# Row vectors spread by GpSimd instead of TensorE, a six-step scan with one matrix, and transposes of the lower 16 bits

## The chip, the cores and the metric

The kernel runs on 8 cores of one Trainium2 chip, each with its own 16 of the 128 channels. The cores exchange nothing. The metric is the device time of the slowest core in microseconds (us). Each core has five engines that run their instructions in order and wait for one another through semaphores: TensorE (PE in the profile; its weight loads are PEld), VectorE (DVE), ScalarE (ACT), GpSimd (POOL) and the queue of SyncE (SP), which here issues DMAs only. POOL also issues the DMAs of the weights.

## The reference, cut to what matters

```
K = 2 Re sum_n Ct[h,n] exp(dtA[h,n] * l)            # 128 channels, 64 modes, l < 2048
y = causal convolution of x with K, + x*D, masked to a length per channel row
q, s = dynamic_quant(y as bf16 * inv_gate), and again with inv_up     # 8-bit integers, one scale a row
gate, up = (q @ w_gate.T)*s*s_gate, (q @ w_up.T)*s*s_up               # 2048 -> 1024
h = clip(silu(gate)*up, -10, 10) as bf16 ; qi, si = dynamic_quant(h * inv_inter)
out = x + (qi @ w_down.T)*si*s_down                                   # 1024 -> 2048
```

`inv_gate`, `inv_up`, `s_gate`, `s_up`, `inv_inter` and `s_down` are row vectors. They multiply along the free axis, so each must stand in all 128 partitions.

## The kernel before, in words

A core takes its 16 channels in 4 groups of 4 (`GROUPS`, `CPG`). A group is 128 rows (4 channels x 32 batch items) of 2048 positions.

**Parameters and tables.** DVE, POOL and ACT raise the modes to powers and build the convolution kernel K and the tables `d` (`make_d`, POOL) for each group. `high_c` (ACT) and `low_c` (POOL or DVE) split a table into a high and a low 16-bit part, `turn_b` (PE) transposes it, `turned_b` (ACT) copies it out of PSUM. `high_part` (ACT) and `low_part` (POOL) split the input in the same way; POOL's `low_part` frees the slot for SP's next load of x.

**Convolution.** The 2048 positions are 8 blocks of 256. `states(g)` (PE) makes what each block adds to the 64 modes, 7 states a channel. A scan then carries the states on: `double(g, n)` (PE) multiplies states by a power of the mode matrices and adds them further on, `high_states` (ACT) and `low_states` (DVE) take the result out of PSUM as two 16-bit parts, and the next step needs both. Before, there are three doubling steps with shifts of 1, 2 and 4 states, over 192, 160 and 96 columns, and each step has its own matrix, which `rotation(g, j)` builds (two operations of 128x512, on POOL or DVE). `within` and `from_states` (PE, together `convolve`) then give y, `y_rows` (ACT) copies it out.

**Feed-forward.** For group i: `turn_y` (PE), `scaled`, `largest`, `scale`, `rounded_gate` (DVE) and `rounded_up` (POOL) quantize. The sum with 1.5*2^23 leaves the integer in the low bits of a float32. `rounded` (ACT) subtracts the constant and writes bf16 integers, `turn_q` (PE) transposes these, `turned_q` (ACT) copies them out, `gate_up` (PE) multiplies. `gate`, `up`, `inner` (DVE), `silu` (ACT), `rounded_inner` (DVE and ACT), `turn_inner`, `down` (PE) and `result` (DVE) follow.

**Order.** It is written out by hand for each engine. The feed-forward of group i-1 and of group i-2 stands between the convolutions of group i and i+1; the scan of group i+1 stands between the four `gate_up` pieces of group i-1.

**Row vectors, before.** SP loads 18 rows of 512 (`rows_t`), PE spreads each to 128 partitions with a matmul by a selection column (`spread`, L1580, 18 calls of two float32 passes) and ACT copies each out of PSUM (L774, 18 copies). `rotation` is L611 on POOL and L1172 on DVE, `double` L1440, `rounded` L741, `high_states` L720, `low_states` L1117.

Of the kernel before, what the change touches and what calls it, by code (L numbers as in the profile page):

```python
# [6 lines left out]
F32 = mybir.dt.float32  # L7
BF16 = mybir.dt.bfloat16
F16 = mybir.dt.float16
I32 = mybir.dt.int32  # L10
# [30 lines left out]
NPOW = 11  # L41
# [3 lines left out]
ROWS = 18  # L45
SPREAD_AT = (4, 2, 12)
# [10 lines left out]
def program(nc, x_tok, x_conv, lens, params, d_row, w_gate, s_gate, w_up, s_up, w_down, s_down, inv_gate, inv_up,  # L57
            inv_inter, out):
    ctx = ExitStack()
    with ctx:  # L60
# [26 lines left out]
        pick = sb("pick", [ROWS, ROWS], F32)  # L87
# [6 lines left out]
        lam16 = sb("lam16", [P, 2, STEPS, H, 2], F16)  # L94
# [5 lines left out]
        lam0 = sb("lam0", [P, 2, 2, CPG, 2, MODES], F16)  # L100
# [8 lines left out]
        q_up = xs[:, 1, :].bitcast(BF16)[:, 0:L]  # L109
        q_of = (q_gate[:, :], q_up)  # L110
# [9 lines left out]

        def hidden(m):

            room = xs[:, 1 if m == GROUPS - 1 else 0, :]
            return (room[:, 0:INNER], room[:, INNER:L], room[:, INNER:INNER + INNER // 2].bitcast(BF16),
                    room[:, INNER + INNER // 2:L].bitcast(BF16))
# [8 lines left out]
        def early(n, dt):  # L134
# [6 lines left out]
        lam1 = early(2 * 2 * CPG * 2 * MODES, F16).rearrange("p (s v c f n) -> p s v c f n", s=2, v=2, c=CPG, f=2)  # L141
# [4 lines left out]
                  lam0[:, :, :, :, :, :].rearrange("p a b c d e -> p (a b c d e)").bitcast(F32))  # L146
# [5 lines left out]
        lam_of = [lam1 if g == 1 else lam0[:, :, :, :, :, :] for g in range(GROUPS)]  # L152
# [26 lines left out]
        def scratch(*shape):  # L179
# [5 lines left out]
            if len(shape) == 3:  # L185
# [22 lines left out]
        rows_t = tab_t[:, :, :, :].rearrange("p a b c -> p (a b c)").bitcast(F32)[0:ROWS, 0:512]  # L208

        row_of = [inv_gu[:, g, 512 * n:512 * n + 512] for g in range(2) for n in range(4)]  # L210
        row_of += [row[:, 512 * n:512 * n + 512] for row in (sw_g, sw_u, inv_i) for n in range(2)]
        row_of += [sw_d[:, 512 * n:512 * n + 512] for n in range(4)]
# [1494 lines left out]
```

## Time and profile before

| | before |
|---|---|
| time, median of 3 runs (lowest to highest) | 226.75 us (225.43 to 226.95) |
| the profiled execution, own time | 225.21 us |
| its span, slowest core | 222.9 us |
| PE, DVE, ACT, POOL busy | 191.1, 173.2, 99.6, 105.7 us |
| span of the eight cores | 217.7 to 222.9 us |

The span goes from the first to the last instruction of a core; the execution's own time is 2.3 us longer. All times in the rows are microseconds from the start of the span of the slowest core. Busy time is no measure of the bound by itself: PE's time before 42 us is to a large part `spread`, which nothing but PE and ACT waits for.

### The profile page before, as it was taken

The page shows a single profiled execution, that of the slowest core. Times are in us where ns is not written, and L with a number is a line of the kernel's source. Part 1 is how long each engine was busy: PE and PEld are TensorE (multiplying, and loading weights), DVE is VectorE, ACT ScalarE, POOL GpSimd, SP SyncE. Part 2 cuts the span into 40 slices and gives each one's busy share as a digit, 9 for nine tenths or more (in the row PEclk, how much of TensorE's full clock was granted, in tenths as well). Part 3 has the DMA queues.
Part 4 walks back from the last instruction along what each step waited for, and adds up shares of the span by engine and source line. Part 5 has one row for each costly group of instructions (what it writes and reads, how often), then busy time and mean ns, then how long its engine had stood idle before and what let it go on. Part 6 is the DMA issues. An engine that isn't in the chain of part 4 may idle for free.

```text
span 222.9 us, 3226 instructions; the slowest of 8 cores (217.7 to 222.9 us)
## 1 busy us (share of the span) xinstructions
PE 191.1 (86%) x1191; PEld 108.8 (49%) x1191; DVE 173.2 (78%) x318; ACT 99.6 (45%) x145; POOL 105.7 (47%) x124
## 2 busy tenths in 40 slices
PE   0199999995865899999929599999999999999992
PEld 0043423544743778765507436565674454444451
DVE  6930999969899979999996469773839997818843
ACT  2036663236721477888615914538190039430300
POOL 8343876997894029992590361851000002000392
PEclk9999999999696999999988969999999999999998
DMA  3999995110289999999999862670000258000054
GB/s 32 149 234 177 203 162 96 44 50 4 43 142 167 249 180 148 208 151 130 186 204 204 168 186 97 141 234 4 3 0 0 97 146 325 1 3 0 0 219 157
DMA packets 16372, 27.56 MB, mean 124 GB/s; under 512 B 1620, under 2 KB 5972, under 8 KB 16102
## 3 DMA queue, kind: packets, MB, share of 16 engines
q0 software_dynamic: 5312, 12.58, 36.0%
q1 hardware_dynamic: 11046, 14.79, 23.6%
q8 instruction: 9, 0.15, 0.2%
q14 instruction: 5, 0.04, 0.1%
HBM read 35.73 MB, written 4.22 MB: 179 GB/s over the span
## 4 chain that ended last, share of the span: by engine, by line
PE 48%; DVE 26%; issue 8%; ACT 8%; POOL 3%; DMA 3%; SPq 1%; DVEq 0%; ACTq 0%; POOLq 0%
PE mm_ps L1534 6%; PE y_ps L1534 6%; PE tp_ps L1580 5%; PE mm_ps L1580 5%; PE s_ps L1580 5%; DVE amax L1191 4%; DVE xs L1184 3%; DMA tab_t<-s_down 3%; PE y_ps L1463 3%; PE s_ps L1566 3%; PE y_ps L1476 3%; ACT qT L746 3%; DVE wd L1172 2%; ACT y L728 2%; POOL u L497 2%
## 5 line engine op out<-in xcount | busy, mean ns | idle before, releaser
L1534 PE MATMUL y_ps<-wu,qT 128*128 128x512 bf16 x128 | 28.6, 379 | 0.0
L1534 PE MATMUL mm_ps<-wg,qT 128*128 128x512 bf16 x128 | 28.6, 379 | 0.0
L625 POOL TENSOR_SCALAR xs<-xs,rs 128x2048 f32<-128x2048 f32 x4 | 7.9, 1980 | 41.8 <-DVE rs L1200 41.8
L497 POOL TENSOR_TENSOR u<-x_stage,u 128x512 f16<-128x512 f32 x8 | 9.7, 1223 | 33.5 <-ACT u L687 33.5
L1184 DVE TENSOR_TENSOR xs<-tp_ps,inv_gu 128x1024 f32<-128x1024 bf16 x16 | 18.6, 1215 | 7.7 <-PE tp_ps L1493 7.7
L1580 PE MATMUL tp_ps<-tab_t,pick 18*128 18x512 f32 x12 | 11.1, 1077 | 10.3 <-DMA tab_t<-s_down 10.3
L1534 PEld LDWEIGHTS mm_ps<-wg,qT 128*128 128x128 bf16 x128 | 12.3, 98 | 13.9
L1534 PEld LDWEIGHTS y_ps<-wu,qT 128*128 128x128 bf16 x128 | 12.3, 98 | 13.7
L728 ACT ACTIVATE y<-y_ps 128x512 bf16<-128x512 f32 x16 | 9.5, 596 | 20.9 <-PE y_ps L1476 20.8
L1191 DVE TENSOR_REDUCE amax<-xs 128x1 f32<-128x2048 f32 x8 | 18.2, 2277 | 0.1
L611 POOL TENSOR_TENSOR lam<-i,lam 128x512 f16<-128x512 f16 x16 | 18.1, 1157 | 0.0
L678 POOL TENSOR_TENSOR inv_gu<-xo,inv_gu 128x512 f32<-128x512 f32 x4 | 5.0, 1267 | 24.4 <-DVE xo L1269 24.4
L1566 PE MATMUL mm_ps<-wd,tab_t 128*128 128x512 bf16 (+1 forms) x56 | 13.7, 400 | 2.7 <-DMA wd<-w_down 2.7
L1463 PE MATMUL y_ps<-u,tab_t 128*128 128x512 f16 x36 | 11.0, 420 | 5.1 <-DVE xs L1219 4.4
L1440 PE MATMUL s_ps<-xst,lam 128*128 128x192 f16 (+2 forms) x108 | 9.7, 247 | 6.3 <-DVE xst L1117 6.2
L741 ACT ACTIVATE q_gate<-xs 128x1024 bf16<-128x1024 f32 x8 | 8.0, 1049 | 12.2 <-DVE xs L1205 12.2
L720 ACT ACTIVATE xst<-s_ps,sign 128x768 f16<-128x768 f32 (+3 forms) x12 | 7.9, 658 | 11.6 <-PE s_ps L1440 7.7
L1440 PEld LDWEIGHTS s_ps<-xst,lam 128*128 128x128 f16 x108 | 8.3, 107 | 8.9 <-issue 4.8
L746 ACT ACTIVATE qT<-tp_ps 128x1024 bf16<-128x1024 bf16 x12 | 11.6, 1021 | 1.3 <-PE tp_ps L1516 1.3
L1219 DVE SCALAR_TENSOR_TENSOR xs<-y_ps,sc,sw_u 128x512 f32<-128x512 f32 x8 | 6.0, 745 | 8.0 <-PE y_ps L1534 8.0
L687 ACT ACTIVATE u<-x_stage 128x512 f16<-128x512 f32 x8 | 4.8, 629 | 15.0 <-DMA x_stage<-x_conv 15.0
L1580 PEld LDWEIGHTS tp_ps<-tab_t,pick 18*128 18x128 f32 x12 | 3.6, 321 | 15.3 <-issue 14.0
(261 smaller groups left out, 449.0 us busy)
## 6 DMA issues: line engine op xcount, KB each, us to landing
wg<-w_gate POOLq DMA_DIRECT2D x4, 1024.0 KB, 17.6
wu<-w_up POOLq DMA_DIRECT2D x4, 1024.0 KB, 26.8
wd<-w_down POOLq DMA_DIRECT2D x4, 1024.0 KB, 25.8
x_stage<-x_conv SPq DMA_DIRECT2D x10, 256.0 KB, 11.7
inv_gu<-x_tok SPq DMA_DIRECT2D x2, 1024.0 KB, 7.3
out<-inv_gu SPq DMA_DIRECT2D x7, 256.0 KB, 2.5
qT<-x_conv SPq DMA_DIRECT2D x6, 256.0 KB, 13.6
tab_t<-kpad SPq DMA_DIRECT2D x3, 512.0 KB, 6.1
```

What stands on the lines that cost most here:

```text
L497: pool.tensor_tensor(out=u_of[g][:, c, 1, :], in0=x_slots[slot_of(n)], in1=u_of[g][:, c, 0, :], op=ALU.subtract).then_inc(u_lo, 1)
L611: pool.tensor_tensor(out=lam_of[g][:, j % 2, v, :, :, :].rearrange("p c f n -> p (c f) n"), in0=i64[:, :].unsqueeze(1).to_broadcast([P, 2 ...
L728: act.activation(y[:, :, c, :], y_ps[:, c % 2, :].rearrange("p (i b) -> p i b", b=B), ACT.Copy, scale=1.0 / KSCALE).then_inc(y_ready, 1)
L741: act.activation(q_of[g][:, part], xs[:, g, part], ACT.Copy, bias=-ROUND).then_inc(q_ready, 1)
L746: act.activation(qT[:, n // 2, 8 * (n % 2):8 * (n % 2) + 8, :].rearrange("p k t -> p (k t)"), qT_ps[i][n], ACT.Copy).then_inc(qT_sb, 1)
L1184: last = dve.tensor_tensor(out=xs[:, g, part], in0=tp_ps[:, half, :], in1=inv_gu[:, g, part], op=ALU.mult)
L1191: dve.tensor_reduce(amax[:, g:g + 1], xs[:, g, :], axis=AX.X, op=ALU.max, apply_absolute_value=True).then_inc(amax_ready, 1)
L1440: last = pe.matmul(s_of[g][:, c, B * d:SCOLS], lam_of[g][:, n % 2, w, c, :, :].rearrange("p f n -> p (f n)"), xst_of[g][:, v, c, 0:SCOLS - ...
L1463: pe.matmul(y_ps[:, s, :], tab_t_g[:, c, w, 0:P], u[:, c, v, :], start=(w == 0 and v == 0), stop=False, skip_group_check=True)
L1534: last = pe.matmul(gu_ps[n], qT[:, g, k, :], w[:, k, 512 * half:512 * half + 512], start=(k == 0), stop=(k == NB - 1))
L1566: last = pe.matmul(dn_ps[m][n][:, 0:width], qiT_of[m % 2][:, k, :], wd[:, k, first:first + width], start=(k == 0), stop=(k == KIN - 1))
L1580: pe.matmul(spread_ps[n % len(spread_ps)], pick[:, n:n + 1].to_broadcast([ROWS, P]), rows_t, start=True, stop=True).then_inc(spread_done, 1)
```

## The change

Four edits, made together.

1. **Row vectors.** `spread` goes from PE and ACT. SP loads each row vector into partition 0 of its place (2 and 4 small DMAs, now after the first two x loads of group 1), and POOL's `partition_broadcast` copies it in place to 128 partitions: two of 2048 elements for `inv_gu`, then three of 1024 and one of 2048. DVE's `mask(0, 0)` waits for the first two, `low_states(2, 2)` for the other four.
2. **Up weights.** The four loads of `w_up` (POOL) stood after `low_part(1, *)`; two now stand before the powers, two before `low_part(0, 2)`.
3. **Scan.** Six steps of shift 1 (32 columns each) with one matrix per group. `rotation` is called 4 times instead of 12, `double` 24 times instead of 12, `high_states` and `low_states` 28 times each instead of 16. In `gate_up` the step stands in the middle of a piece (`step`).
4. **Lower 16 bits.** `rounded` and ACT's half of `rounded_inner` are gone (20 copies). `turn_q` and `turn_inner` transpose every second 16-bit word of the float32 numbers, and the copy out of PSUM reads them as int16. The buffers of `hidden` move with it, and some waits: `gate` no longer waits for `rounded`, `up(m, 0)` waits for `turn_q(m+1, 0)`.

```diff
+        q_of = [xs[:, g, :].bitcast(BF16).rearrange("p (l w) -> p l w", w=2)[:, :, 0] for g in range(2)]
...
             load_w(0, 12)
+            load_w(1, 0)
+            load_w(1, 4)
...
+            load_w(1, 8)
+            load_w(1, 12)
...
             low_part(0, 2)
             low_part(0, 3)
+            pool.wait_ge(inv_in, 32)
+            for g in range(2):
+                pool.partition_broadcast(inv_gu[:, g, :], inv_gu[0:1, g, :]).then_inc(inv_spread, 1)
...
-            rotation(0, 0)
-            rotation(0, 1)
+            rotation(0)
             for c in range(CPG):
                 low_part(1, c)
-            for k in range(0, NB, 4):
-                load_w(1, k)
+            pool.wait_ge(rows_in, 64)
+            for row in (sw_g, sw_u, inv_i, sw_d):
+                pool.partition_broadcast(row[:, :], row[0:1, :]).then_inc(rows_spread, 1)
             make_d(2)
...
             def high_states(g, n):
-                a, b = SPLITS[n]
+                a, b = n, n + 1
...
-                                   qT_ps[i][n], ACT.Copy).then_inc(qT_sb, 1)
+                                   qT_ps[i][n].bitcast(I16), ACT.Copy).then_inc(qT_sb, 1)
...
-                        last = pe.matmul(s_of[g][:, c, B * d:SCOLS],
-                                         lam_of[g][:, n % 2, w, c, :, :].rearrange("p f n -> p (f n)"),
-                                         xst_of[g][:, v, c, 0:SCOLS - B * d], start=False, stop=(w == 1),
+                        last = pe.matmul(s_of[g][:, c, B * n + B:B * n + 2 * B],
+                                         lam_of[g][:, w, c, :, :].rearrange("p f n -> p (f n)"),
+                                         xst_of[g][:, v, c, B * n:B * n + B], start=False, stop=(w == 1),
...
                 for n in range(4):
-                    gate_up(i - 1, n)
-                    if more and n < STEPS:
-                        double(i + 1, n)
+                    gate_up(i - 1, n, (0, 1, 3, 5)[n] if more else None)
+                    if more and n in (1, 2):
+                        double(i + 1, 2 * n)
```

Three places show how the instructions stand. The first is POOL between the table of group 0 and the table of group 2. `u0` and `wd` are halves of the split input, `lam0` is group 0's matrix. Before:

```order
L576 TENSOR_TENSOR wd<-wd 128x512
L497 TENSOR_TENSOR u0<-qT,u0 128x512 x2
L633 TENSOR_TENSOR wd<-z_all,es 128x256 x2
L636 TENSOR_TENSOR wd<-wd 128x256
L611 TENSOR_TENSOR lam0<-i64,lam16 128x512 x4
L497 TENSOR_TENSOR wd<-x_stage,wd 128x512 x2
L497 TENSOR_TENSOR wd<-qT,wd 128x512 x2
L467 DMA wu<-w_up 128x4x1024 x4
L591 TENSOR_TENSOR wd<-z_all,es 128x1024 x2
```

```order
L560 TENSOR_TENSOR wd<-wd 128x512
L453 DMA wu<-w_up 128x4x1024 x2
L479 TENSOR_TENSOR u0<-qT,u0 128x512 x2
L609 ISA
L609 ISA inv_gu<-inv_gu 128x2048 x2
L614 ISA
L614 TENSOR_TENSOR wd<-z_all,es 128x256 x2
L617 TENSOR_TENSOR wd<-wd 128x256
L589 TENSOR_TENSOR lam0<-i64,lam16 128x512 x2
L479 TENSOR_TENSOR wd<-x_stage,wd 128x512 x2
L479 TENSOR_TENSOR wd<-qT,wd 128x512 x2
L624 ISA
```

Two exchanges, two broadcasts and two DMA issues stand ahead of group 0's matrix, and two of four matrix operations are gone. What follows on POOL, up to group 2's table:

```order
L624 ISA sw_g<-sw_g 128x1024
L624 ISA sw_u<-sw_u 128x1024
L624 ISA inv_i<-inv_i 128x1024
L624 ISA sw_d<-sw_d 128x2048
L576 ISA
L576 TENSOR_TENSOR wd<-z_all,es 128x1024 x2
L580 TENSOR_TENSOR wd<-wd 128x1024
L479 TENSOR_TENSOR u0<-x_stage,u0 128x512
L597 TENSOR_TENSOR tab_c0<-wd,tab_c0 128x4x256
```

Two more exchanges and four broadcasts take the place of the four weight loads ahead of `make_d(2)`. The third place is ACT between the two quantized groups of the first `gate_up`; `xst0` is the state's high part. Before:

```order
L741 ACTIVATE q_gate<-xs 128x1024 x2
L720 ACTIVATE xst0<-s_ps,sign 128x4x64
L753 ACT_TABLE_LOAD
L753 ACTIVATE xs<-xs 128x512 x2
L746 ACTIVATE qT<-tp_ps 128x1024 x2
L720 ACTIVATE xst0<-s_ps,sign 128x4x96
```

And in the change, from the same table load on:

```order
L718 ACT_TABLE_LOAD
L718 ACTIVATE q_gate<-q_gate 128x512
L697 ACTIVATE xst0<-s_ps,sign 128x4x32
L718 ACTIVATE q_gate<-q_gate 128x512
L711 ACTIVATE qT<-tp_ps 128x1024 x2
L697 ACTIVATE xst0<-s_ps,sign 128x4x32 x2
```

The copies of `rounded` (L741) are gone, and the last two of seven state copies stand behind the two copies of `turned_q(1, 0)`, of which the first is waited for by DVE's `low_states(2, 5)`, with `up(0, 0)` behind it.

## Rows read from the trace of the kernel before

**Rows 1.** Busy time by stretch: PE, PEld, DVE, ACT, POOL, clock, DMA

```profile
138.10:173.90 35.80, 35.32 (x262) 21.62 (x262) 25.11 (x36) 16.03 (x22) 9.65 (x8) 1.00 0.22 62
173.90:222.90 49.00, 44.56 (x249) 22.05 (x247) 34.09 (x55) 14.27 (x18) 10.64 (x8) 0.99 0.30 106
```

**Rows 2.** Who waited for whom: us in total, times, longest

```profile
PE y_ps L1463 <- DVE xs L1219: 4.4, 1, 4.4
...
PE mm_ps L1566 <- DMA wd<-w_down: 2.7, 1, 2.7
```

**Rows 3.** Timeline, the first x loads and their last copy: start, us, engine, line

```profile
3.44 1.81 SPq L368 DMA_DIRECT2D x_stage<-x_conv  x2
...
20.62 0.63 ACT L687 ACTIVATE u<-qT 128x512 f16<-128x512 f32 x1 [1.91 <-DMA qT<-x_conv]
```

**Rows 4.** Timeline of POOL: start, us, engine, line, operation

```profile
1.30 0.19 POOL L477 MEMSET ident<- 128x128 f16 x1
1.55 0.19 POOL L479 TENSOR_SCALAR_AFFINE_SELECT pick<-pick 18x18 f32<-18x18 f32 x1
...
39.76 1.59 POOL L576 TENSOR_TENSOR wd<-wd 128x512 f32<-128x512 f32 x1
41.31 2.30 POOL L497 TENSOR_TENSOR u<-qT,u 128x512 f16<-128x512 f32 x2
43.58 1.18 POOL L633 TENSOR_TENSOR wd<-z_all,es 128x256 f32<-128x256 f32 x2
...
45.52 4.92 POOL L611 TENSOR_TENSOR lam<-i,lam 128x512 f16<-128x512 f16 x4
...
62.66 4.27 POOL L591 TENSOR_TENSOR wd<-z_all,es 128x1024 f32<-128x1024 f32 x2
67.01 2.67 POOL L595 TENSOR_TENSOR wd<-wd 128x1024 f32<-128x1024 f32 x1
...
83.41 2.13 POOL L619 TENSOR_TENSOR tab_c<-wd,tab_c 128x1024 f16<-128x1024 f32 x1 [0.82 <-ACT tab_c L703]
```

**Rows 5.** Groups by shape: busy us, mean ns of one, idle before

```profile
L625 POOL TENSOR_SCALAR xs<-xs,rs 128x2048 f32<-128x2048 f32 x4 | 7.9, 1980 | 41.8 <-DVE rs L1200 41.8
...
L467 POOL DMA_DIRECT2D wu<-w_up x4 | 3.0, 770 | 0.0
...
L1172 DVE TENSOR_TENSOR wd<-i,lam 128x512 f16<-128x512 f16 x6 | 7.7, 1323 | 0.0
...
L1172 DVE TENSOR_TENSOR lam<-i,lam 128x512 f16<-128x512 f16 x2 | 5.0, 2536 | 0.0
...
L746 ACT ACTIVATE qT<-tp_ps 128x1024 bf16<-128x1024 bf16 x12 | 11.6, 1021 | 1.3 <-PE tp_ps L1516 1.3
...
L720 ACT ACTIVATE xst<-s_ps,sign 128x256 f16<-128x256 f32 x3 | 1.4, 463 | 0.6 <-PE s_ps L1440 0.6
...
L1117 DVE SCALAR_TENSOR_TENSOR xst<-s_ps,sign,xst 128x256 f16<-128x256 f32 x3 | 1.4, 475 | 1.1 <-ACT xst L720 1.1
```

**Rows 6.** Timeline of PE, three marks of the convolution's start

```profile
56.58 1.15 PE L1440 MATMUL s_ps<-xst,lam 128*128 128x192 f16 x12 [3.33 <-DVE xst L1117]
...
80.39 1.07 PE L1493 MATMUL tp_ps<-ident,y 128*128 128x128 bf16 x16 [0.18 <-ACT y L728]
...
85.94 1.06 PE L1408 MATMUL mm_ps<-ident,tab_c 128*128 128x128 f16 x16
```

**Rows 7.** DMA issues: engine, count, KB each, us from issue to landing

```profile
tab_t<-kpad SPq DMA_DIRECT2D x3, 512.0 KB, 6.1
...
kpad<-tab_c SPq DMA_DIRECT2D x1, 8.0 KB, 15.2
```

**Rows 8.** Chain of waits, the three steps of group 3: start, us, what

```profile
144.59 0.99 PE s_ps L1440 x12
...
149.03 0.83 PE s_ps L1440 x12
...
154.21 0.51 PE s_ps L1440 x12
```

More of the change, by code:

```diff
@@ L9 @@
 F16 = mybir.dt.float16
+I16 = mybir.dt.int16
 I32 = mybir.dt.int32
@@ L649, in _ @@
             low_part(2, 3)
-            rotation(2, 0)
+            rotation(2)
             pool.wait_ge(conv_done, 2 * CPG)
@@ L729, in y_rows @@
                                scale=1.0 / KSCALE).then_inc(y_ready, 1)
-            def rounded(i, g):
-                act.wait_ge(t_ready[g], i + 1)
-                if i > 0:
-                    act.wait_ge(qT_done, 4 * i - 2 + 2 * g)
-                for half in range(2):
-                    part = slice(L // 2 * half, L // 2 * half + L // 2)
-                    if g == 1 and half == 1:
-                        act.wait_ge(q_ready, 4 * i + 3)
-                    act.activation(q_of[g][:, part], xs[:, g, part], ACT.Copy, bias=-ROUND).then_inc(q_ready, 1)
             def turned_q(i, g):
@@ L868, in _ @@
                 silu(i - 1, 0)
+                if more:
+                    high_states(i + 1, 2)
                 silu(i - 1, 1)
                 if more:
-                    high_states(i + 1, 2)
+                    high_states(i + 1, 3)
                 turned_q(i, 0)
-                rounded(i, 1)
                 if more:
-                    high_states(i + 1, 3)
+                    high_states(i + 1, 4)
+                if more:
+                    high_states(i + 1, 5)
+                    high_states(i + 1, 6)
             turned_q(GROUPS - 1, 1)
-            rounded_inner(GROUPS - 2)
             turned_inner(GROUPS - 2)
@@ L1353, in _ @@
                 gate(i - 1, 0)
+                if more:
+                    low_states(i + 1, 2)
                 gate(i - 1, 1)
                 if more:
-                    low_states(i + 1, 2)
+                    low_states(i + 1, 3)
+                    low_states(i + 1, 4)
                 up(i - 1, 0)
@@ L1518, in turn_q, with gate_up @@
                     last.then_inc(qT_done, 1)
-            def gate_up(m, n):
+            def gate_up(m, n, step=None):
                 g, half = n // 2, n % 2
@@ L1535, in gate_up @@
                                      w[:, k, 512 * half:512 * half + 512], start=(k == 0), stop=(k == NB - 1))
+                    if step is not None and k == NB // 2 - 1:
+                        double(m + 2, step)
                 last.then_inc(gu_done, 1)
             def turn_inner(m):
-                pe.wait_ge(qi_ready, m + 1)
+                pe.wait_ge(ti_ready, m + 1)
+                if m == TAIL:
+                    pe.wait_ge(qT_sb, 4 * GROUPS)
+                if m > TAIL:
+                    pe.wait_ge(qiT_sb, 2 * m)
                 for k in range(KIN):
@@ L1624, in _ @@
             turn_y(1)
-            gate_up(0, 0)
-            double(2, 0)
+            gate_up(0, 0, 0)
             turn_q(0, 1)
-            gate_up(0, 1)
-            double(2, 1)
-            gate_up(0, 2)
+            gate_up(0, 1, 1)
             double(2, 2)
+            gate_up(0, 2, 3)
+            double(2, 4)
             turn_q(1, 0)
-            gate_up(0, 3)
+            gate_up(0, 3, 5)
             for i in range(2, GROUPS):
```

245 lines of the change are left out of this document (100 added, 145 removed).

## The prediction, made before the changed kernel had run

> **What bounds the kernel now.** I read the busy time by stretch first, then the waits, then the timeline of the stretch that the change rebuilds. From 138 us on TensorE is the bound: it is busy 35.3 of 35.8 us and then 44.6 of 49.0 us at the full clock [rows 1]. Nothing that the change takes from ACT or DVE there can shorten it. Between 111 and 138 us PE has two gaps, 4.4 us for DVE's `up` and 2.7 us for the down weights [rows 2]. Before 92 us the kernel is a relay: no engine bounds it, and what counts is when three events come. Group 0's first scan step runs at 56.58 us, `turn_y(0)` at 80.39 us, `turn_b(2)`, which needs group 2's table from POOL, at 85.94 us [rows 6]. From there PE has hardly a gap until 111 us. So the sum goes by how far `turn_b(2)` moves, and then by what PE gains or loses behind it.
>
> **The price that decides.** In the change POOL exchanges its library of code four times in this stretch (the bare ISA rows). The trace of before has one such instruction, to the library that is already in place, between the memset that ends at 1.49 us and the select that starts at 1.55 us: 0.06 us [rows 4]. That is the lower bound; POOL is not made faster by an exchange, so there is no gain below it. A real exchange, where code must be fetched from memory, is not in the trace. Its nearest rows are DMAs of this kernel: 6.1 us for `tab_t<-kpad`, and 15.2 us for 8 KB that went out in the middle of the weight loads [rows 7]. I call the price X and take 6.1 us, since an exchange here is a fetch that POOL waits for, in a stretch whose weight loads are lighter than those that the 15.2 us row met. The range keeps both ends.
> The Trainium skill, GPSIMD Engine Reference, section Instruction dispatch, says that the first call after a library is loaded pays about 6 us (5.95 us measured); taken four times it would give 239.4 us where my rows give 240.0 us. The one reload that the trace shows, 0.06 us, does not agree with it, but it changes nothing in the library, so it may be no test.
>
> **POOL up to group 0's matrix.** The x loads are issued after the parameters and no longer after six small row loads, so they go out at about 1.2 instead of 3.44 us; the copy of the last one waits for its landing until 20.62 us and holds the sines behind it [rows 3]. I take 2.0 us off everything behind (bounds 0 and 2.25). POOL's `d0` part then ends at 39.3 instead of 41.3 us [rows 4]. From there, each term one row:
> - two weight DMA issues, 2 x 0.77 = 1.5 [rows 5]
> - `low_part(0, 2)` and `(0, 3)`: 2.3 [rows 4]
> - exchange: X
> - two broadcasts of 2048 elements. The nearest row is POOL's one-input operation on 128x2048, 1.98 us [rows 5]; 4.0 for both (bounds: half and double)
> - exchange: X
> - the fourth channel of `d1`: 1.9, from 43.58 to 45.52 us [rows 4]
> - two of the four matrix operations of 4.92 us: 2.5 [rows 4]
>
> The sum is 51.5 + 2X for the first scan step, against 56.58 us. DVE and ACT are not later: ACT's 18 copies are gone, and with them PE's 18 spreads.
>
> **From there to `turn_y(0)`.** Before it takes 80.39 - 56.58 = 23.8 us. DVE loses its six surplus matrix operations of eight (7.7 + 5.0 us for the eight, so 9 to 10 us) [rows 5]. In return two groups take six steps each instead of three. One round is 12 matmuls (at most 0.51 us, the price of 96 columns [rows 8]), an ACT copy and a DVE operation. For 256 columns these are 0.46 and 0.48 us [rows 5]; for 128 I estimate 0.37 and 0.35 from the difference to wider ones. With 0.1 us between engines a round is 1.4 us. The two groups overlap, but steps 3 to 5 of group 0 and all of group 1 stand behind `states(1)`, whose last input waits on ACT for step 2. Walking the order through I get `low_part(1, 3)` done 7.5 us after the first step and `turn_y(0)` 23.2 us after it (bounds 20 and 27), so at 74.7 + 2X. `turn_b(2)` follows PE's order 5.55 us later [rows 6]: **80.3 + 2X**.
>
> **POOL up to `turn_b(2)`.** After `low_part(1, 3)` at 59.0 + 2X come X, four broadcasts (5120 elements at the rate of the 1.98 us row: 5.0), X, `make_d(2)` from 62.66 to 69.68 us (7.0), one `low_part` (1.15) and `low_c(2)` (2.13) [rows 4, 5]: **74.3 + 4X**. Beyond X = 3.0 us this is the later of the two. At X = 6.1 it gives 98.7 us, 12.8 us later than 85.94. ACT stands at `high_c(2)` meanwhile, with `y_rows(1, *)` behind it, so PE cannot use the time.
>
> **Behind it.** The feed-forward chain loses `rounded` (about 2 us for two halves), but PE was dense there from 92 to 111 us. Against that, `high_states(2, 5)` stands behind the two copies of `turned_q(1, 0)` (1.02 us each [rows 5]), DVE waits at `low_states(2, 5)` and `up(0, 0)` comes some 2.5 us later. This falls into the 4.4 us gap's own cause and is then mostly covered by the wait for the down weights [rows 2], whose second pair is issued 2 us earlier with `rotation(2, 1)` gone. I take +0.5 us (bounds -3 and +3). From 138 us on: three steps of 0.99 + 0.83 + 0.51 = 2.3 us [rows 8] become six of at most 0.51, 3.1 us, so +0.8; and step 5 waits in the middle of `gate_up` for a DVE operation that stands behind `inner`, for which I take +0.9 (bounds 0 and 2). ACT's lost copies in the tail give back 0.2 us. Together +2.0 us.
> The up weights need PE only at about 100 us and cost nothing; their cover is 40 us deep. The strided reads of `turn_q` and the int16 copies I cost at nothing; if the strided weight loads took twice as long, 160 transposes of 56 ns would add up to 9 us, 5 of them in the dense part.
>
> **Sum.** 225.2 (profiled execution) + 12.8 + 2.0 = 240.0 us. The profiled execution lies 1.5 us under the median of the runs, 226.75; I put the median at **241 us**.
>
> **Rivals.**
> - *The exchange costs next to nothing* (this is the faster side). Its place is the same four ISA rows, its price 0.06 us each. Then `turn_b(2)` comes at 80.4 us, 5.5 us earlier, and the sum is 225.2 - 5.5 + 2.0 = 221.7 us, some 223 in the median. For it speaks the only such row of the trace; against it that nothing had to be fetched there. It gains over 1% below X = 0.7 us; from X = 1.8 us on the gain is eaten.
> - *Only the exchange away from the ordinary library costs, the way back is free.* Two X of 6.1 are paid, one ahead of the matrix and one ahead of the row broadcasts. The first step is at 57.6 us, `turn_b(2)` at 86.5 us, the sum 225.2 + 0.6 + 2.0 = 227.8 us. Nothing in the trace speaks for or against it.
> - *The steps, not POOL, are the loss.* Six short rounds inside PE's dense part stall it at every step: 12 steps in groups 2 and 3, up to 1.4 us each if none is covered, 17 us. Against it speaks that half a `gate_up` piece (1.7 us) lies between most of them, which covers a round of 1.4 us. With X small it would give about 230 us.
> - *A slow exchange*, X = 8.5 us: `turn_b(2)` at 108.3 us, sum 249.6 us; at the far bound of 15.2 us it would be over 275 us.
>
> **How the numbers follow.** Less than 1% either way (2.3 us) can't be told from no change here. The forecast case, X between 3 and 8.5 us, has 0.44; a slower exchange 0.10; the free way back 0.12, half of it over 1% slower and half the same; the stalling steps or slow strided loads with a cheap exchange 0.07, slower; a cheap exchange 0.27, of which 0.23 is faster and 0.04 (X between 0.7 and 3) the same. Faster 0.23, same 0.10, slower 0.67. The likeliest case's own range is 229 to 250 us. The range 220 to 250 us adds the cheap cases and leaves out the slowest exchanges.
>
> **What would show it.** On POOL, a gap of about 6 us at each of the four ISA rows, where no other engine is waited for; group 0's first scan step near 64 us, `turn_b(2)` near 99 us, ACT idle ahead of `high_c(2)`, PE with a hole between `turn_y(0)` and `turn_b(2)`, and a lower granted clock in it. POOL's broadcasts should last 2 us and 1 us. From `turn_b(2)` to the end the distance should be 2 us longer than before, with a short wait at `low_states(2, 5)`. I would be wrong first through X: gaps under 1 us turn the sign. Next through the strided weight loads, if they last longer than the ones before, or through a broadcast that takes much more than a plain operation of its size.

## The result and the profile after

The changed kernel takes **253.18 us** (median of 4 runs, 252.08 to 254.36) against 226.55 us for the kernel before, measured beside it (median of 4 runs): ratio 1.1185, 95% interval 1.112 to 1.125. The forecast was 241 us with a range of 220 to 250: the sign was right, the size too small by 12 us. The profiled span is 251.1 us against 222.9 us, 28.2 us more.

The page of the changed kernel: busy time, two lines of the 40 slices, the chain. The page is of a core with a span of 251.0 us; the timelines and waits further on are of the slowest core, with 251.1 us.

```profile
PE 164.0 (65%) x1306; PEld 99.8 (40%) x1306; DVE 160.4 (64%) x322; ACT 70.1 (28%) x119; POOL 106.4 (42%) x118
...
PE   0001735300017788129899679988989999999993
...
PEclk9999995755555789756999959999999999999999
...
PE 40%; issue 19%; DVE 16%; POOL 15%; DMA 5%; ACT 2%; SPq 1%; POOLq 0%; DVEq 0%; ACTq 0%
```

PE, DVE and ACT all do less work than before (191.1, 173.2 and 99.6 us then). But the chain holds 19% "issue", 48 us in which an engine waited for nothing that the profile shows; before it was 8%. PE's row has a hole from about 50 to 70 us, and its granted clock is at half there. POOL's timeline (start, length, engine, line, operation, idle time before it) says whose hole it is:

```profile
34.07 1.59 POOL L560 TENSOR_TENSOR wd<-wd 128x512 f32<-128x512 f32 x1
35.61 1.55 POOL L453 DMA_DIRECT2D wu<-w_up  x2
37.17 2.27 POOL L479 TENSOR_TENSOR u<-qT,u 128x512 f16<-128x512 f32 x2
52.59 4.48 POOL L609 PARTITION_BROADCAST inv_gu<-inv_gu  x2 [13.15 <-issue]
69.13 1.18 POOL L614 TENSOR_TENSOR wd<-z_all,es 128x256 f32<-128x256 f32 x2 [12.06 <-issue]
...
71.07 2.04 POOL L589 TENSOR_TENSOR lam<-i,lam 128x512 f16<-128x512 f16 x2
...
79.53 1.15 POOL L479 TENSOR_TENSOR wd<-qT,wd 128x512 f16<-128x512 f32 x1 [1.21 <-ACT wd L664]
86.91 2.01 POOL L624 PARTITION_BROADCAST sw_g<-sw_g  x1 [6.23 <-issue]
88.80 1.30 POOL L624 PARTITION_BROADCAST sw_u<-sw_u  x1
89.96 2.24 POOL L624 PARTITION_BROADCAST inv_i<-inv_i  x1
92.06 3.24 POOL L624 PARTITION_BROADCAST sw_d<-sw_d  x1
105.16 3.77 POOL L576 TENSOR_TENSOR wd<-z_all,es 128x1024 f32<-128x1024 f32 x2 [9.86 <-issue]
...
112.51 2.13 POOL L597 TENSOR_TENSOR tab_c<-wd,tab_c 128x1024 f16<-128x1024 f32 x1
```

The four gaps put down to "issue" stand exactly at the four exchanges: 13.15, 12.06, 6.23 and 9.86 us, 41.3 in all. On PE the three marks of [rows 6], and behind them the first product of `down(0, 0)`:

```profile
73.16 0.50 PE L1395 MATMUL s_ps<-xst,lam 128*128 128x32 f16 x12 [26.66 <-POOL lam L589]
...
96.24 1.07 PE L1448 MATMUL tp_ps<-ident,y 128*128 128x128 bf16 x16 [0.69 <-ACT y L705]
...
116.06 1.82 PE L1364 MATMUL mm_ps<-ident,tab_c 128*128 128x128 f16 x16
...
156.58 3.62 PE L1530 MATMUL mm_ps<-wd,tab_t 128*128 128x512 bf16 x16
```

`turn_b(2)` is at 116.06 us instead of 85.94, 30.1 us later. From there to the end it is 135.0 us, before 137.0: the loss lies wholly ahead of `turn_b(2)`, and 2 us come back behind it.

The waits that go with it (engine, tile, line, who let it go; us, times, longest):

```profile
PE s_ps L1395 <- POOL lam L589: 26.7, 1, 26.7
PE y_ps L1418 <- ACT y L705: 12.7, 1, 12.7
```

Before, the first scan step waited 3.3 us, and for DVE [rows 6]. Both waits are now PE behind POOL, the first directly, the second through ACT, which stands at `high_c(2)` and has `y_rows` behind it:

```profile
111.38 1.06 ACT L680 ACTIVATE tab_c<-wd 128x1024 f16<-128x1024 f32 x1 [13.63 <-POOL wd L580]
```

### The profile page after: what moved, and what is told of

It is laid out like the page before. It is cut to its first block, busy times and chain, and to the rows that moved or that the text cites. A ratio compares the mean times of both kernels' runs of the same rounds, so it can differ in the third digit from the quotient of the medians.

```text
span 251.0 us, 3438 instructions; the slowest of 8 cores (244.7 to 251.1 us)
## 1 busy us (share of the span) xinstructions
PE 164.0 (65%) x1306; PEld 99.8 (40%) x1306; DVE 160.4 (64%) x322; ACT 70.1 (28%) x119; POOL 106.4 (42%) x118
## 4 chain that ended last, share of the span: by engine, by line
PE 40%; issue 19%; DVE 16%; POOL 15%; DMA 5%; ACT 2%; SPq 1%; POOLq 0%; DVEq 0%; ACTq 0%
PE y_ps L1490 9%; PE mm_ps L1490 8%; DMA qT<-x_conv 5%; PE y_ps L1418 3%; PE y_ps L1431 3%; PE mm_ps L1530 3%; PE y_ps L1530 3%; POOL wd L479 3%; DVE xs L1127 2%; PE s_ps L1530 2%; PE tp_ps L1472 2%; POOL wd L576 2%; POOL inv_gu L609 2%; DVE amax L1134 2%; PE y_ps L1421 1%
## 5 line engine op out<-in xcount | busy, mean ns | idle before, releaser
L1395 PE MATMUL s_ps<-xst,lam 128*128 128x32 f16 x216 | 8.4, 179 | 34.1 <-POOL lam L589 27.3
L1537 PE MATMUL y_ps<-u,ident 128*128 128x512 f16 x18 | 6.4, 524 | 24.1 <-POOL xs L536 24.1
L1060 DVE TENSOR_TENSOR wd<-wd 128x1024 f16<-128x1024 f32 x1 | 1.9, 1892 | 25.6 <-ACT wd L680 25.6
L1490 PEld LDWEIGHTS mm_ps<-wg,qT 128*128 128x128 bf16 x128 | 12.1, 98 | 13.2
L1066 DVE SCALAR_TENSOR_TENSOR xst<-s_ps,sign,xst 128x128 f16<-128x128 f32 x21 | 7.3, 345 | 15.4 <-ACT xst L697 15.4
L1490 PEld LDWEIGHTS y_ps<-wu,qT 128*128 128x128 bf16 x128 | 11.9, 97 | 12.8
L697 ACT ACTIVATE xst<-s_ps,sign 128x128 f16<-128x128 f32 x21 | 7.7, 368 | 26.1 <-PE s_ps L1395 21.1
L479 POOL TENSOR_TENSOR u<-x_stage,u 128x512 f16<-128x512 f32 x8 | 9.5, 1196 | 12.2 <-ACT u L664 12.0
L1537 PEld LDWEIGHTS y_ps<-u,ident 128*128 128x128 f16 x18 | 2.1, 124 | 27.2 <-issue 26.5
L711 ACT ACTIVATE qT<-tp_ps 128x1024 bf16<-128x1024 int16 x12 | 11.6, 1021 | 3.3 <-PE tp_ps L1472 3.3
L1530 PE MATMUL mm_ps<-wd,tab_t 128*128 128x512 bf16 (+1 forms) x56 | 12.0, 364 | 0.0
L718 ACT ACTIVATE q_gate<-q_gate 128x512 f32<-128x512 f32 x8 | 5.0, 630 | 23.0 <-DVE q_gate L1156 23.0
L1418 PE MATMUL y_ps<-wd,qT 128*128 128x512 f16 x12 | 4.4, 485 | 10.3 <-ACT y L705 10.3
```

The costliest lines, as they stand in the source:

```text
L479: pool.tensor_tensor(out=u_of[g][:, c, 1, :], in0=x_slots[slot_of(n)], in1=u_of[g][:, c, 0, :], op=ALU.subtract).then_inc(u_lo, 1)
L697: act.activation(xst_of[g][:, 0, :, B * a:B * b], s_of[g][:, :, B * a:B * b], ACT.Copy, scale=sign[:, 0:1]).then_inc(x_hi[g % 2], 1)
L711: act.activation(qT[:, n // 2, 8 * (n % 2):8 * (n % 2) + 8, :].rearrange("p k t -> p (k t)"), qT_ps[i][n].bitcast(I16), ACT.Copy).then_inc ...
L1395: last = pe.matmul(s_of[g][:, c, B * n + B:B * n + 2 * B], lam_of[g][:, w, c, :, :].rearrange("p f n -> p (f n)"), xst_of[g][:, v, c, B * ...
L1418: pe.matmul(y_ps[:, s, :], tab_t_g[:, c, w, 0:P], u[:, c, v, :], start=(w == 0 and v == 0), stop=False, skip_group_check=True)
L1490: last = pe.matmul(gu_ps[n], qT[:, g, k, :], w[:, k, 512 * half:512 * half + 512], start=(k == 0), stop=(k == NB - 1))
```

## Experiments

My theory (A): the loss is the four library exchanges, and a gap's length goes by what the DMA engines carry when it begins, since the two long ones fall into the weight loads. Rivals: the broadcasts themselves; the short scan steps; the early weight loads; and, for the gaps' length, place or direction.

### The exchanges alone, edit 1 alone

*exchange_only* undoes edit 1 (rows through PE and ACT as before) and keeps the four exchanges, with broadcasts of two columns of a spare tile.

```diff
+            pool.partition_broadcast(spare[:, :], spare[0:1, :]).then_inc(spare_out, 1)
```

> The change with the rows spread by PE and ACT as before, and at the two places of the broadcasts one broadcast of two columns of a spare tile, so four exchanges stay and nearly all broadcast work goes. Theory A: gaps of 6 to 13 us stay, 12 to 13 us of broadcasts go: 238 to 244 us. Theory C (the broadcasts, not the exchanges): about 225 us.

240.95 us, ratio 1.0684 (1.0621 to 1.0747). Its gaps sum to 37.6 us, its first scan step comes at 72.56 us and `turn_b(2)` at 104.91 us. It waits for no row load ahead of its broadcasts, so its gaps, and by their likeness those of the changed kernel, are not waits for the small row loads.

*before_bcast* is edit 1 alone on the kernel before: exchanges and broadcasts together.

> The kernel before with edit 1 alone (rows spread by POOL). Theory A: the exchanges alone make the loss: first scan step near 63 us, turn_b(2) 15 to 22 us later than before, 241 to 248 us. Theory B (the scan or the transposes carry a good part of the 26.6 us): under 235 us.

248.92 us, ratio 1.103 (1.0967 to 1.1094), with `turn_b(2)` 26.9 us later than before, where 15 to 22 us were expected. So most of the loss, 10.3 of 11.9%, is in edit 1. The other 1.5% goes with the gaps, which sum to 41.3 us in the changed kernel and to 35.0 us here; no run tests that link alone.

### The rest of the change

*rest_of_change* is edits 2, 3 and 4; *rest_up_late* is 3 and 4; *scan_alone* is 3; *up_early_alone* is 2.

> This is the change with edit 1 undone: the rows are spread by TensorE's 18 matmuls and ACT's 18 copies as before, no library is exchanged; the early up weights, the six-step scan and the transposes of the lower 16 bits stay. Theory A (the whole loss is the exchanges, the rest is worth a little): four exchanges alone on top of this kernel gave 240.9 us, and their gaps on POOL sum to 37.6 us there; with them gone the relay is before's again, turn_b(2) between 83.5 and 87 us, and behind it 2 us are gained (as the traces of before and after show between turn_b(2) and the end: 137.0 and 135.0 us). Time 222.5 us, ratio about 0.985 (0.975 to 0.995). Theory B (the loss is partly in the scan and in the early weights): 228 us or more, ratio above 1.01. Theory C (they are worth nothing): ratio 0.995 to 1.005.

> As rest_of_change, but with the up weights issued where before has them: the six-step scan and the transposes alone. If the early issue is worth something without the exchanges, this is slower than rest_of_change by 0.5 us or more, with PE waiting for wd or wu again; if the early weights delay the small transfers of the relay, it is faster. I expect within 0.5 us of rest_of_change, since before had its up weights well ahead of their use, and the down weights' wait of 2.7 us is the only place where they could help: it goes in either if the wd loads, which wait for POOL's place in the order, are issued earlier.

> The kernel before with the six-step scan alone. Theory A: POOL has six multiplications fewer (about 1.25 us each), so turn_b(2) comes 2 to 3 us earlier; PE has 24 scan step groups of 0.3 us where it had 12, and more stalls at them. Time 223 to 225.5 us, ratio 0.985 to 1.0. Theory B (three more steps for each group cost PE their stalls of 0.3 to 1.3 us): 227 to 229 us, ratio 1.005 to 1.015. The difference to rest_up_late is what the transposes of the lower 16 bits are worth: I expect 1 to 3 us, as ACT's eight rounding copies go.

> The kernel before with the up weights issued early, nothing else. Theory A (the early issue is free and worth nothing, since the up weights were never waited for): ratio 0.997 to 1.003. Theory B (it fills the DMA engines when the small transfers kpad and tab_t and the parameters of the relay go out, which take 15 us in the middle of weight loads): turn_y(0) 3 us or more later, ratio 1.01 to 1.03. Theory C (it brings the down weights forward, whose wait is 2.7 us): ratio 0.988 to 0.995.

| kernel | edits | ratio, 95% interval | `turn_b(2)` | wait for `wd` |
|---|---|---|---|---|
| rest_of_change | 2, 3, 4 | 0.9987 (0.9945 to 1.0028) | 88.75 | none |
| rest_up_late | 3, 4 | 1.0013 (0.9973 to 1.0054) | 85.36 | 3.44 |
| scan_alone | 3 | 0.9979 (0.9939 to 1.0018) | 84.55 | 1.24 |
| up_early_alone | 2 | 0.9958 (0.9927 to 0.999) | 89.81 | none |

Everything but edit 1 is worth nothing that can be measured, or 0.4% at the best (edit 2 alone). I had expected 1.5% for edits 2 to 4, and missed; the 1 to 3 us that I expected of the transposes of the lower 16 bits (rest_up_late against scan_alone) are not there either.

These kernels split the loss, and theory A holds only for the larger part of it. From rest_of_change to exchange_only, which adds the four exchanges, the ratio goes from 0.9987 to 1.0684, and `turn_b(2)` from 88.75 to 104.91 us. From there to the changed kernel, with the long broadcasts on POOL in place of `spread`, it goes on to 1.1185 and 116.06 us. So the exchanges are some 7 of the 12 points and 16.2 of these 27.3 us. The other 11.1 us are mainly the six broadcasts: they last 12.9 us on POOL against 1.2 us for the two short ones, the gaps are 3.7 us longer, and POOL comes to the first exchange 4.6 us earlier (39.44 against 44.07 us).

Edit 2 is a trade: it holds `turn_b(2)` back and takes a wait of about the same size away. First SP's timeline with the early up weights (rest_of_change), then with the late ones (rest_up_late), `kpad` and the load behind it:

```profile
55.22 0.89 SPq L417 DMA_DIRECT2D kpad<-q_gate  x2
65.93 0.40 SPq L373 DMA_DIRECT2D tab_t<-kpad  x1
```

```profile
54.36 0.67 SPq L417 DMA_DIRECT2D kpad<-q_gate  x2
56.23 0.40 SPq L373 DMA_DIRECT2D tab_t<-kpad  x1
```

SP waits for the two transfers of 8 KB to `kpad` before it issues `tab_t`: 10.7 us from issue to issue amid the weights, 1.9 us without them. Against it, with the late weights PE waits for the down weights, which are issued behind the up weights:

```profile
129.68 6.22 PE L1556 MATMUL mm_ps<-wd,tab_t 128*128 128x512 bf16 x16 [3.44 <-DMA wd<-w_down]
```

### What sets a gap's length

*up_late* is the changed kernel with edit 2 undone, so that the up weights are issued ahead of the third exchange and not of the first. *one_batch* does all six broadcasts between one pair of exchanges. *one_batch_up_late* does both.

> The change with the four up-weight loads back behind low_part(1, 3), ahead of the row broadcasts. Theory A1 (an exchange is a code fetch that queues behind the weight traffic): the first two gaps fall from 13.2 and 12.1 us to 6 to 8 us each, the third, now behind four fresh weight loads, rises from 6.2 to 12 to 13 us; the first scan step comes 10 to 12 us earlier, the total changes by less than 4 us. Theory A2 (the price depends on the exchange's place or direction, not on the traffic): all four gaps stay as they are, and the total is 253 to 255 us.

> The change with all six broadcasts in one batch behind low_part(0, 3), so two exchanges of the library in place of four. Theory A (the exchanges are the loss, 6 to 13 us each): the gaps of 6.2 and 9.9 us go, the batch lasts 10 to 13 us, the first scan step comes 6 to 8 us later than in the change (near 80 us), make_d(2) follows low_part(1, 3) at once, and turn_b(2) is bound by PE's order, 28.6 us behind the first step, near 108 us against 116 us: 244 to 246 us. Theory B (the six short scan rounds are the loss): 253 us, unchanged. Theory C (the broadcasts themselves are the loss): unchanged too, as all six stay.

> All six broadcasts between one pair of exchanges, and the up weights issued behind them, so that no weight load is issued just ahead of either gap. One batch took 245.3 us with gaps of 12.9 and 11.5 us. Theory A (a gap is long when weight loads are in flight): the first gap is 6.7 us (as in up_late and before_bcast), the second 7 to 10 us, the sum 14 to 17 instead of 24.4, and the time 236 to 240 us, ratio 1.045 to 1.065. Theory B (a gap's length goes by its place or its direction): gaps of 12 to 13 and 11 to 12 us again, time 244 to 247 us.

one_batch (245.25 us) came as theory A had it. That it is faster with all six broadcasts in place speaks for the exchanges as a loss, and against the scan steps and the broadcasts as the only one. one_batch_up_late (235.69 us) has the gaps that were expected, and is a little faster than the 236 us at the lower end.

The next kernels ask what must be in flight. *one_load* is up_late with one of the four weight loads (1 MB) early. *plain_traffic* is up_late with four plain copies of 1 MB, which convert nothing and go through SP, not POOL; *plain_ahead* issues the same copies some 7 us earlier (the `wait_ge` in the cut below stands in plain_ahead only).

```diff
+            sp.wait_ge(es_ready, 1)
+            for k in range(0, 8, 2):
+                sp.dma_start(wu_f[:, 1024 * k:1024 * k + 2048].rearrange("p (k n) -> p k n", k=2),
+                             w_up[k:k + 2, :, :].rearrange("k p n -> p k n")).then_inc(extra_in, 16)
```

> up_late with one of the four up weight loads (1 MB as it lands) issued early, right behind POOL's d0 part and some 3 us ahead of the first exchange; the other three stay late. The first gap was 6.75 us with none and 12.5 to 14 us with four. If the gap's length goes by the software queue being under way at all: 11 to 13 us. If the exchange waits behind what is queued, it goes by the amount: 7.5 to 9.5 us, and the sum over four gaps falls 3 to 5 us below that of the first reading.

> up_late (the changed kernel with the up weights issued late; its first gap was 6.75 us with DMA engines busy 0.34) plus four plain copies of 1 MB each, f32 to f32, from w_up into the room of the up weights, issued by SP right behind group 1's x loads, at about 40 us; they serve nothing but traffic. Theory T (the fetch of the code stands behind other transfers on the DMA engines, whoever issued them): the first gap grows to 11 to 14 us. Theory P (POOL itself still works for the weight loads that it issued, which convert f32 to bf16 and are in POOL's software queue): the first gap stays at 6.6 to 6.9 us. The time of the whole kernel decides nothing here; it should be 2 to 8 us above up_late's 253 us under T.

> plain_traffic with its four plain copies of 1 MB issued by SP when the second table's last factor is ready, at about 31 us, some 5 us ahead of the first exchange, so that they are in full flight when it begins; group 1's last two x loads stand behind them. Theory T (the fetch of the code stands behind any transfer that is in flight): the first gap is 10 to 14 us, as 6.8 us before was only because the copies were issued 0.4 us ahead of it. Theory P (only POOL's own converting loads lengthen it): 6.6 to 7.2 us again. The whole time decides nothing here.

| kernel | gaps, profiled core (us) | sum | `turn_b(2)` | ratio |
|---|---|---|---|---|
| changed kernel | 13.15, 12.06, 6.23, 9.86 | 41.3 | 116.06 | 1.1185 |
| up_late | 6.75, 9.91, 13.66, 11.87 | 42.2 | 115.81 | 1.1206 (1.115 to 1.1262) |
| before_bcast | 6.63, 9.41, 6.30, 12.70 | 35.0 | 112.82 | 1.103 |
| exchange_only | 11.54, 12.65, 6.21, 7.19 | 37.6 | 104.91 | 1.0684 |
| one_batch | 12.88, 11.58 | 24.5 | 107.35 | 1.0866 (1.0811 to 1.0921) |
| one_batch_up_late | 6.67, 7.44 | 14.1 | 94.49 | 1.0415 (1.035 to 1.048) |
| one_load | 13.10, 6.86, 12.42, 12.94 | 45.3 | | one run, 256.62 us |
| plain_traffic | 6.80, 9.72, 13.86, 12.16 | 42.5 | 115.96 | one run, 253.4 us |
| plain_ahead | 13.82, 10.15, 14.23, 11.63 | 49.8 | | one run, 261.67 us |

What was in flight, by windows over the gaps (window, its length; busy time and instructions of PE, PEld, DVE, ACT, POOL; granted clock; DMA share; GB/s). The changed kernel's four:

```profile
39.40:52.60 13.20, 6.17 (x40) 4.97 (x40) 4.93 (x7) 2.76 (x4) 0.05 (x2) 0.63 1.06 175
57.10:69.10 12.00, 0.00 (x0) 0.00 (x0) 0.00 (x0) 0.00 (x0) 0.00 (x0) 0.50 0.88 166
80.70:86.90 6.20, 4.63 (x77) 3.63 (x75) 1.95 (x6) 1.96 (x6) 0.00 (x0) 0.77 0.16 43
95.30:105.20 9.90, 4.42 (x43) 3.14 (x40) 8.16 (x8) 2.15 (x4) 0.04 (x1) 0.94 0.63 108
```

The two gaps of one_batch_up_late:

```profile
37.70:44.40 6.70, 4.98 (x40) 4.12 (x40) 5.08 (x9) 2.58 (x4) 0.04 (x2) 0.75 0.33 78
54.50:61.90 7.40, 0.00 (x0) 0.00 (x0) 0.00 (x0) 0.00 (x0) 0.01 (x1) 0.50 0.00 0
```

The first gap of plain_traffic, then of plain_ahead:

```profile
37.50:44.30 6.80, 5.27 (x35) 4.39 (x36) 5.11 (x9) 2.40 (x3) 0.06 (x1) 0.50 0.96 232
```

```profile
37.60:51.40 13.80, 5.99 (x40) 4.85 (x40) 5.36 (x9) 2.76 (x4) 0.03 (x1) 0.62 0.87 289
```

And the second gap of one_load, in which no DMA moves anything:

```profile
55.30:62.10 6.80, 0.00 (x0) 0.00 (x0) 0.00 (x0) 0.00 (x0) 0.00 (x0) 0.50 0.00 0
```

Look at the DMA share, the last number but one. An exchange away from the ordinary library with the DMA engines a third busy takes 6.0 to 7.0 us on each of the eight cores of one_batch_up_late; back, with nothing moving, 6.7 to 7.4 us. With the engines full from its beginning the first takes 12.5 to 14.0 us on the eight cores of the changed kernel. Three readings fall as the sole cause. *Place:* up_late moved four DMA issues, and the first gap fell from 13.2 to 6.8 us while the third rose from 6.2 to 13.7. *Direction:* both directions are seen short and long. But the way back may be the more sensitive one: the second gap of up_late took 9.9 us at a share of 0.29, with only the load of `tab_t` in flight, and the first 6.8 us at 0.34. *POOL's own converting loads:* in plain_ahead nothing of POOL's queue moves (its share of the first gap is 0.4%, SP's is 86.4%), and the gap is 13.8 us, 11.2 to 13.8 on the eight cores. The amount matters little: one load of 1 MB made the first gap 10.6 to 13.1 us on the eight cores, four made it 12.5 to 14.0. So the expectation that one load costs 7.5 to 9.5 us fell.

plain_traffic alone would have misled me. Its copies were issued 0.4 us after POOL came to the exchange; on the profiled core the gap stayed at 6.8 us with DMA share 0.96, on the others it was 5.9 to 11.4 us. So bulk in flight ahead of the exchange lengthens it on every core, and what is issued just behind its beginning lengthens it on some: in plain_traffic six of the eight gaps are over 7.2 us, against 6.1 to 6.9 us in up_late. The fourth gap of the changed kernel is of this kind. It begins at 95.30 us with the engines nearly idle (share 0.12 until 97 us), and SP issues `tab_t` and two loads of `xo` 0.3 us and more behind that:

```profile
95.58 0.38 SPq L360 DMA_DIRECT2D tab_t<-kpad  x1
96.01 1.05 SPq L374 DMA_DIRECT2D xo<-x_tok  x2
```

It is 9.9 and 9.2 us on two cores and 7.0 to 7.7 us on the other six. What decides between the two is not shown. Nor is why an exchange under load takes 6 us more, or that it waits as a transfer behind others: the few packets of the instruction queues have no times of their own in these views.

up_late came out as its first reading had it in the time (252.95 us), the first scan step (61.84 us), the first gap and the third, which rose by 7.4 us. The second fell only to 9.9 us, and the fourth rose by 2.0 us. Moving the weights from one exchange to the next bought nothing; behind the last exchange, as in one_batch_up_late, they cost no gap.

### Can the row vectors be had more cheaply?

*rows_by_dma* lets SP read each row into all 128 partitions, and moves DVE's masks three steps back; *rows_by_dma_up_late* is the same with late up weights. There is no exchange and no `spread`.

```diff
+                sp.dma_start(inv_gu[:, g, :], src.rearrange("(o n) -> o n", o=1).to_broadcast([P, L])).then_inc(inv_in, 16)
```

> The changed kernel with the rows spread by neither GpSimd nor TensorE: SP reads each row from memory into all 128 partitions with one DMA (inv_gate and inv_up behind load_t(1), the four others behind group 2's x loads), and DVE's two masks of the gate move three steps back so that they don't wait. No library is exchanged. Theory A (the loss is the exchanges, and what the change gains ahead of them is real): POOL's d0 part ends near 36 us as in after, 5.7 us ahead of before, group 0's first scan step comes at 50 to 52 us, turn_b(2) at 80 to 84 us. Time 219 to 224 us, ratio 0.967 to 0.99. Theory B (the 4.5 MB more that the DMAs write, 23 us of all 16 engines at the 200 GB/s of the trace, delay tab_t and group 2's x): turn_b(2) at 88 us or later, 227 to 232 us, ratio 1.00 to 1.025.

> As rows_by_dma, with the up weights issued where before has them. In the kernels without exchanges the early up weights held turn_b(2) back by 3.4 us (88.75 against 85.36 us) and took away the wait for the down weights (3.4 us). Theory A: the same here, turn_b(2) 3 us earlier than in rows_by_dma and a wait for wd of 3 to 5 us at the first down matmul; the two times within 1 us.

237.32 us, ratio 1.0466 (1.041 to 1.0522), and 234.73 us, 1.0372 (1.0301 to 1.0443). Both of the expectation's mechanisms are there, and the second wins, by more than its case had (227 to 232 us): `turn_b(2)` comes at 98.98 us. With late up weights it comes at 87.78 us, but PE waits 5.5 us for them; the two times lie 2.6 us apart, where I had expected less than 1 us. The first scan step of rows_by_dma is at 46.07 us, 10.5 us ahead of before. But the DMAs move 32.3 MB instead of 27.6, `tab_t` and group 2's x stand in them, and the lead is lost twice over:

```profile
46.07 0.45 PE L1387 MATMUL s_ps<-xst,lam 128*128 128x32 f16 x12 [1.10 <-DVE xst L1058]
...
93.43 1.07 PE L1440 MATMUL tp_ps<-ident,y 128*128 128x128 bf16 x16 [0.69 <-ACT y L697]
```

```profile
DVE inv_gu L1095 <- DMA inv_gu<-inv_up: 22.2, 1, 22.2
...
PE y_ps L1410 <- DMA tab_t<-kpad: 12.3, 1, 12.3
```

*x_first* and *x_first_up_late* keep `spread` on PE and ACT, but issue the six small row loads behind group 0's x loads and the lengths; *x_then_rows* and *x_then_rows_up_late* issue them directly behind the x loads. In all four ACT's first six copies of rows stand together behind the sines; before, four stood ahead of them.

> rest_of_change (no exchange, rows spread by TensorE) with the six small row loads issued behind group 0's x loads and the lengths instead of ahead of them, and ACT's first four copies of rows moved to where its next two stand. If the 5.7 us that POOL's d0 part gained in the changed kernel come from the order of these small loads: the d0 part ends at 36 to 38 us instead of 41.4 to 41.5 us, the first scan step comes at 50 to 52 us. The early up weights then hold kpad (12 us in rows_by_dma), so turn_b(2) gains less: 84 to 88 us; time 222 to 226.5 us, ratio 0.98 to 1.0. If they come from ACT's 18 copies and PE's spreads having gone: the d0 part ends at 40 us or later and the ratio is 0.995 to 1.005.

> x_first with the six row loads directly behind group 0's four x loads (ahead of the lengths). In x_first they were issued at 6.7 us, TensorE waited for them until about 18 us, and ACT's twelve-odd copies then came 1.7 us apart. If what counts is only how early the rows land: issued at 3.1 us they land at 8 to 13 us, the d0 part ends at 37 to 39 us instead of 42.2, first scan step 53 to 56 us, time 224 to 227 us, ratio 0.99 to 1.005. If ACT's copies stand on the path wherever the rows land (six copies of 0.6 us, with TensorE's 1.1 us between them): first step 58 us or later, ratio 1.01 to 1.02.

> As x_first, with the up weights issued where before has them, so that kpad and tab_t go out on quiet DMA engines. Order of the small loads: first scan step at 49 to 51 us, turn_b(2) at 79 to 83 us, a wait of 3 to 7 us for the down weights; time 220 to 225 us, ratio 0.97 to 0.995. Otherwise as rest_up_late, 1.00.

> The same with the up weights issued late. x_first_up_late was 3.1 us slower than x_first, by a wait of 4.1 us for the down weights. First case: 223 to 228 us, ratio 0.985 to 1.01; second case: 230 us or more, ratio 1.02 or more.

Ratios 1.0163 (1.0122 to 1.0204) and 1.0042 (1.0011 to 1.0073); with late up weights 1.0307 (1.0267 to 1.0346) and 1.019 (1.0126 to 1.0255). The two x_first kernels are slower than either of their cases. x_then_rows is in its better case by its ratio, but not by its time (229.09 us) or its first scan step, and x_then_rows_up_late is in its worse case by its time (233.05 us). Group 0's x does come early: ACT's last copy of it is at 11.87 us in x_first, against 20.31 us in rest_of_change. But now the rows land late, and six of ACT's copies of them, each behind a matmul of PE, stand ahead of the square roots (x_first; two of the six, then DVE's wait for the first root):

```profile
19.67 0.60 ACT L747 ACTIVATE inv_gu<-tp_ps 128x512 f32<-128x512 f32 x1 [3.48 <-PE tp_ps L1572]
21.38 0.60 ACT L747 ACTIVATE inv_gu<-tp_ps 128x512 f32<-128x512 f32 x1 [1.11 <-PE tp_ps L1572]
...
29.60 0.18 DVE L1024 TENSOR_SCALAR xs<-xs 128x16 f32<-128x16 f32 x1 [9.31 <-ACT xs L773]
```

The first scan step is at 60.93 (x_first) and 59.05 us (x_then_rows), later than the 55.53 us of rest_of_change. These orders do not give early x and early rows together. None of the versions beats the kernel before by more than up_early_alone's 0.4%.

## Why the prediction was wrong

Up to `turn_b(2)` the mechanism was right and a size was off; behind it the sign was wrong as well, by a smaller amount. **The step that failed is the price of an exchange**: X = 6.1 us taken for all four ("in a stretch whose weight loads are lighter than those that the 15.2 us row met"), 13.15, 12.06, 6.23 and 9.86 us measured. 4X was 24.4 us, the gaps are 41.3: 16.9 us too little. The premise was the fault: edit 2 of the same change put two MB of up weights directly ahead of the first exchange, and my own [rows 7] had a small transfer of 15.2 us amid weights. That row went into one rival only. I wrote that the range keeps both ends of X, but 250 us is reached at an X of about 8.5 us, and the row of 15.2 us lies outside it. Had I taken it for the first two exchanges, which fall among loads, `turn_b(2)` would have come at 74.3 + 30.4 + 12.2 = 116.9 us and the sum to 258 us, 5 us above the profiled execution. one_load and plain_ahead show that a load ahead of the exchange lengthens it to between 10.6 and 13.8 us.

The other terms up to `turn_b(2)`, forecast 98.7 us and measured 116.06 us:

- POOL's `d0` part: 39.3 us forecast, 35.66 measured, so -3.6. The x loads went out only 2.3 us earlier (1.17 against 3.44 us), but the first two now ahead of the gate weights (1.38 us) and no longer behind them (1.85 us): ACT's last copy of group 0's x is at 15.36 us against 20.62 [rows 3], 5.3 us earlier. I had bounded this by the distance of the issues, 2.25 us. It is much the same error as with X: a load's landing went by what was issued ahead of it. In x_first, where the six row loads go behind the x loads, the same copy is 8.4 us earlier than in rest_of_change.
- The `inv` broadcasts: 4.0 us forecast, 4.48 measured. The four of the rows: 5.0 forecast, 8.4 measured (86.91 to 95.30 us), +3.4. In one_batch_up_late the same four take 5.8 us (48.73 to 54.51 us); why they take longer here isn't shown.
- From the first step to `low_part(1, 3)`: 7.5 us forecast, 7.5 measured (73.16 to 80.68). From the first step to `turn_y(0)`: 23.2 forecast, 23.1 measured. The rounds of the scan with their 0.37 and 0.35 us came out at 368 and 345 ns.

-3.6 + 16.9 + 0.5 + 3.4 is 17.2 of the 17.4 us.

**Behind `turn_b(2)`** I had forecast +2.0 us and it was -2.0. To `down(0, 0)` it is 40.5 instead of 42.6 us, since the wait for the down weights (2.7 us) is gone with the early up weights; I had let it stand as cover for a late `up(0, 0)`. From `down(0, 0)` to the end it is 94.5 us, before 94.4: the 0.8 us for longer steps and 0.9 for the stalls do not show in the total. Stalls are there, 0.3 to 1.3 us at five of the twelve steps; what gave their time back is not shown.

**The rivals.** The cheap exchange (0.27), the free way back (0.12) and the stalling steps are out: no gap is under 5.8 us, the way back costs 6.6 us and more, and scan_alone is at 0.9979. The slow exchange (0.10) has it: at its X = 8.5 us it gave 249.6 us, while the mean of the four gaps is 10.3 us.

**The strided reads** cost nothing, as forecast: the transposes' weight loads stay at 98 ns and the int16 copies at 1021 ns.

The Trainium skill, GPSIMD Engine Reference, section Instruction dispatch, gives about 6 us for the first call after a library is loaded. The first gaps of one_batch_up_late agree with it (6.0 to 7.0 us on eight cores); those under load, up to 14 us, lie beyond it, and each way back to the ordinary library cost a gap of its own, 6.7 us at the least in one_batch_up_late.

## What to carry to other kernels

A library exchange of GpSimd stops the engine for 6 us or more, and longer with bulk loads in flight: count every change of library in both directions, put all calls of one library together (one pair less gave 7 us here, weights behind the last exchange another 10), and place it where no bulk load is in flight or about to be issued. Count the new work itself too: with the broadcasts came some 11 of the 27 us that edit 1 adds ahead of `turn_b(2)`. Ask of every small transfer on a critical chain what is issued ahead of it, whichever queue that is on: the same edit that frees one wait held `kpad` for 9 us more. An edit whose operation is off the busy engine isn't free for that: POOL was at 47%, but at that moment it was the relay's only runner.

## What the runs showed of the hardware

- An exchange away from the ordinary library takes 5.9 to 7.0 us where the DMA share over the gap is 0.34 or less (one_batch_up_late, up_late, before_bcast), and 12.5 to 14.0 us where the four weight loads are in flight when it begins; 1 MB in flight suffices for 10.6 to 13.1 us. Copies issued 0.4 us behind its beginning lengthened it on six of eight cores (plain_traffic).
- The way back takes 6.6 to 7.4 us with nothing moving (exchange_only, one_batch_up_late), and 9.9 us beside the load of `tab_t` at a share of 0.29 (up_late).
- `partition_broadcast` in f32: 2048 elements take 2.2 to 2.3 us and 1024 elements 1.3 us in one_batch_up_late; the four of the rows in the changed kernel take 1.3 to 2.2 us for 1024 elements and 3.2 us for 2048.
- Two loads of 8 KB amid weight loads held the step that waits for them until 10.7 us after their issue, and 1.9 us without them.
- While PE did nothing in the second gap (57.1 to 69.1 us) its granted clock stood at 0.50 (1.2 GHz). It was 0.52 from 103.4 to 116.0 us, with PE busy for 2.9 of 12.6 us, and the 16 transposes of `turn_b(2)` behind that took 1.82 us instead of 1.06.
